# A two-attention and FFN block on 8 cores: where maxima are turned, when the down-weight tiles are built, and the order of the FFN rounds

## The edit

Seven pieces change. (1) In the first attention the turned maxima go into the free columns of the bank pair that the shifted scores will use, where they were in the banks of the values product, and the order of the stage is altered; four of its six down-weight tiles leave it, and the last tile there goes to bank 0. (2) Before the second attention only the first half of the first spread is made (banks 0 and 1), and the second query and key projections and the spread's other half follow behind the first scores. (3) The remaining 14 down-weight tiles sit in every second score step (from step 4 on), none behind the last score; VectorE takes its part of a tile one score later. (4) The tail behind the last score has a new order, with the moments between the last values products. (5) The FFN has two gate buffers; ScalarE computes the silu of later rounds before it splits the product of earlier ones, and two moments groups stand where four of five fillers were. (6) The table for silu is loaded ahead of the last heads' copy. (7) GpSimd waits for the masked x before its second chunk and not before its third.

```diff
 PAIR1_BANKS = (2, 4, 6)
-ORDER1 = [("s1", 0), ("v1", 0), ("s1", 1), ("turn1", 0), ("v1", 1), ("t1", 0), ("turn1", 1), ("s1", 2), ("t1", 1),
-          ("s1", 3), ("values1", 0), ("turn1", 2), ("t1", 2), ("values1", 1), ("turn1", 3), ("gen", 0), ("t1", 3),
-          ("values1", 2), ("gen", 1), ("gen", 2), ("values1", 3), ("gen", 3), ("proj", 0), ("proj", 1), ("gen", 4),
-          ("proj", 2), ("gen", 5), ("proj", 3)]
+ORDER1 = [("s1", 0), ("v1", 0), ("s1", 1), ("turn1", 0), ("v1", 1), ("t1", 0), ("s1", 2), ("turn1", 1),
+          ("values1", 0), ("t1", 1), ("s1", 3), ("turn1", 2), ("values1", 1), ("t1", 2), ("turn1", 3), ("values1", 2),
+          ("t1", 3), ("proj", 0), ("proj", 1), ("values1", 3), ("proj", 2), ("gen", 0), ("proj", 3), ("gen", 1)]
 GEN1 = sum(kind == "gen" for kind, _ in ORDER1)
 
 
-PAIRS1 = [(kind, arg, half) for kind, arg in ORDER1 if kind in ("s1", "t1", "gen") or (kind, arg) == ("proj", 0)
-          for half in range(2 if kind in ("s1", "t1") else 1)]
+PAIRS1 = [("t1" if kind == "turn1" else kind, arg, half) for kind, arg in ORDER1
+          if kind in ("s1", "turn1", "gen") and (kind, arg) != ("gen", GEN1 - 1) or (kind, arg) == ("proj", 0)
+          for half in range(2 if kind in ("s1", "turn1") else 1)]
 PROJ_BANK = PAIR1_BANKS[PAIRS1.index(("proj", 0, 0)) % len(PAIR1_BANKS)]
...
-def shifted_step(m, kt):
-    return 8 * (m // 2) + ((14, 16, 17, 20) if m % 2 else (10, 11, 13, 15))[kt]
-GENS = {9: (6, 7), 20: (8,), 23: (9,), 26: (10,), 29: (11,)}
-IDLES = {0: 3, 1: 1, 5: 1, 7: 1, 9: 1, 10: 2, 11: 2, 12: 2, 13: 2, 14: 2}
+SHIFTED = {0: (7, 9, 10, 12), 1: (11, 13, 14, 16)}
+VALUES = (13, 15, 17, 19)
+GENS = {4: (2,), 5: (3,), 6: (4,), 8: (5,), **{2 * i - 2: (i,) for i in range(6, IT)}}
+IDLES = {2: 2, 3: 1, 9: 2, 11: 1}
 
 
 def tensor_order():
 
-    after = {i: [] for i in range(STEPS + 8)}
-    spreads = [("spread", (1, 0)), ("spread", (1, 1)), ("v2", 0), ("v2", 2)] + \
-        [("spread", (g, side)) for g in (2, 3) for side in range(2)]
-    for i, step in enumerate(spreads):
-        after[1 + i].append(step)
+    after = {i: [] for i in range(STEPS + 16)}
+    for i, step in ((0, ("query", 1)), (1, ("key", 1)), (2, ("first", 0)), (3, ("spread", (1, 0))),
+                    (4, ("spread", (1, 1))), (5, ("v2", 0)), (6, ("v2", 2)), (7, ("spread", (2, 0))),
+                    (8, ("spread", (2, 1))), (11, ("spread", (3, 0))), (15, ("spread", (3, 1)))):
+        after[i].append(step)
     for m in range(NM - 1):
         after[CT * (m + 1)].append(("turn", m))
-    for g in range(NG - 1):
+    for g in range(NG):
         for kt in range(CT):
-            for m in (2 * g, 2 * g + 1):
-                i = shifted_step(m, kt)
-                after[i if i != STEPS else STEPS - 1].append(("shifted", (m, kt)))
-            after[8 * g + 15 + 2 * kt].append(("values", (g, kt)))
+            for e in range(2):
+                after[8 * g + SHIFTED[e][kt]].append(("shifted", (2 * g + e, kt)))
         if g < NG - 2:
-            after[8 * g + 23].append(("out", g))
+            after[8 * g + 21].append(("out", g))
+    for g in range(NG):
+        for kt in range(CT):
+            after[8 * g + VALUES[kt]].append(("values", (g, kt)))
     order = []
     for i in range(STEPS):
         order += [("score", 2 * i), ("score", 2 * i + 1)] + after[i]
         order += [("idle", PV2_BANK)] * IDLES.get(i, 0)
         order += [("gen", tile) for tile in GENS.get(i, ())]
-    order += [("turn", NM - 1), ("shifted", (5, 2)), ("values", (2, 1)), ("shifted", (6, 0)), ("shifted", (5, 3)),
-              ("gen", 12), ("values", (2, 2)), ("shifted", (6, 1)), ("gen", 13), ("values", (2, 3)), ("shifted", (6, 2)),
-              ("gen", 14), ("out", NG - 2), ("shifted", (6, 3)), ("gen", 15)]
-    order += [("moments", (n, 0, NG - 1)) for n in range(3)]
-    for kt in range(CT):
-        order.append(("shifted", (NM - 1, kt)))
-        if kt:
-            order.append(("values", (NG - 1, kt - 1)))
-    order += [("moments", (3, 0, NG - 1)), ("values", (NG - 1, CT - 1)), ("out", NG - 1)]
+    order += [("turn", NM - 1), ("shifted", (5, 3)), ("shifted", (6, 1)), ("values", (2, 2)), ("shifted", (6, 2)),
+              ("values", (2, 3)), ("shifted", (6, 3)), ("shifted", (7, 0)), ("shifted", (7, 1)), ("values", (3, 0)),
+              ("shifted", (7, 2)), ("values", (3, 1)), ("shifted", (7, 3)), ("out", NG - 2),
+              ("moments", (0, 0, NG - 1)), ("values", (3, 2)), ("moments", (1, 0, NG - 1)), ("values", (3, 3)),
+              ("moments", (2, 0, NG - 1)), ("out", NG - 1), ("moments", (3, 0, NG - 1))]
     return order + [("moments", (n, NG - 1, NG)) for n in range(EARLY_Z)]
...
 RING = [step for step in ORDER if step[0] in ("score", "turn", "out")]
-PAIRS = [step for step in ORDER if step[0] in ("spread", "v2", "shifted", "gen")]
+PAIRS = [step for step in ORDER if step[0] in ("first", "spread", "v2", "shifted", "gen")]
 PAIR_BANKS = (2, 4)
+def vector_order():
+    order, late = [], []
+    for step in ORDER:
+        if step[0] == "gen":
+            late.append([step, 1])
+        elif step in RING:
+            order.append(step)
+            if step[0] == "score":
+                for tile in late:
+                    tile[1] -= 1
+                order += [tile for tile, left in late if left == 0]
+                late = [tile for tile in late if tile[1]]
+    return order
+VECTOR_ORDER = vector_order()
...
         z = probs_flat[0][:, 0:2 * L].rearrange("p (b n) -> p b n", b=2)
-        gate = probs_flat[1][:, 0:2 * L].rearrange("p (g n) -> p g n", g=2)
+        gates = probs_flat[1][:, 0:4 * L].rearrange("p (b g n) -> p b g n", b=2, g=2)
...
         def pair1_bank(slot):
+            if slot == ("gen", GEN1 - 1, 0):
+                return 0
             return PAIR1_BANKS[PAIRS1.index(slot) % len(PAIR1_BANKS)]
...
             for c in range(CHUNKS):
-                if c == 2:
+                if c == 1:
                     pool.wait_ge(S["x1_masked"], LT)
...
             key_high(0)
-            query_high(1)
             act.wait_ge(S["picks_made"], 2)
             act.wait_ge(S["spread"], 1)
-            nc.scalar.activation(r(q2[:, 0:2, :]), psum[:, 0:2, :], ACT.Identity, bias=pick[:, PICKS * P:])\
+            nc.scalar.activation(r(q2[:, 0, :]), psum[:, 0, :], ACT.Identity, bias=pick[:, PICKS * P:])\
                 .then_inc(S["spread_act"], 1)
+            query_high(1)
             key_high(1)
+            def first_out(arg, bank):
+                nc.scalar.activation(r(q2[:, 1, :]), psum[:, bank, :], ACT.Identity, bias=pick[:, PICKS * P:])
+                nc.scalar.activation(r(k2[:, 1, :]), psum[:, bank + 1, :], ACT.Copy).then_inc(S["pair_out"], 1)
...
                 act.wait_ge(S["pair_filled"], i + 1)
-                {"spread": spread_out, "v2": values2_out, "shifted": exponents, "gen": weights_first}[kind](
+                {"first": first_out, "spread": spread_out, "v2": values2_out, "shifted": exponents, "gen": weights_first}[kind](
                     arg, PAIR_BANKS[i % 2])
                 if i in HEADS_OUT:
                     heads_out(HEADS_OUT[i])
+            nc.scalar.activation(warm[:], ones[:, 0:1], ACT.Silu)
             heads_out(NG - 1)
-            nc.scalar.activation(warm[:], ones[:, 0:1], ACT.Silu)
...
+            def silu(n):
+                act.wait_ge(S["gu_ready"], n + 1)
+                if n >= 2:
+                    act.wait_ge(S["inter_out"], n - 1)
+                bank = GU_BANKS[n % 2]
+                nc.scalar.activation(gates[:, n % 2], psum[:, bank:bank + 2, 0:L], ACT.Silu).then_inc(S["silu_out"], 1)
             z_copy(0)
             z_copy(1)
-            for n in range(NT):
-                act.wait_ge(S["gu_ready"], n + 1)
-                if n:
-                    act.wait_ge(S["inter_out"], n)
-                bank = GU_BANKS[n % 2]
-                nc.scalar.activation(gate[:], psum[:, bank:bank + 2, 0:L], ACT.Silu).then_inc(S["silu_out"], 1)
-                if n + 2 < NT:
-                    z_copy(n + 2)
+            silu(0)
+            z_copy(2)
+            silu(1)
+            z_copy(3)
+            def inter_high(n):
                 act.wait_ge(S["inter_out"], n + 1)
                 if n >= 2:
                     act.wait_ge(S["down_step"], n - 1)
                 nc.scalar.activation(r(inter_part(n, 0)), inter_psum(n), ACT.Copy).then_inc(S["inter_high"], 1)
+            inter_high(0)
+            for n in range(NT):
+                if n + 1 < NT:
+                    inter_high(n + 1)
+                if n + 2 < NT:
+                    silu(n + 2)
+                if n + 4 < NT:
+                    z_copy(n + 4)
...
                 dve.wait_ge(S["max1_turned"], g + 1)
-                nc.vector.tensor_scalar(query_max[:, g, :], psum[:, g % 2, 0:P], -1.0, None, ALU.mult)\
+                turned = psum[:, pair1_bank(("t1", g, 0)), L + P:]
```

(73 more changed lines are left out.)

## The computation

```python
def reference(x, cond, ...):                   # x 8 x 256 x 512, float32
    h = causal_conv(x, cond, conv_b)           # depthwise, 8 taps from cond
    q, k, v = heads(h @ qkv_w.T + qkv_b, 16)   # 16 heads of 32
    s = q @ k.T / sqrt(32) + slope * (pos_k - pos_q)
    x = x + softmax(where(causal, s, -1e9)) @ v @ out_w.T + out_b
    # second attention: over the 512 channels, 16 heads of 16 of the positions
    q2, k2, v2 = (W @ x for W in (Wq, Wk, Wv))
    s2 = (q2.T @ k2 / sqrt(16) + b) * mask + (1 - mask) * -1e30   # mask = cond
    y = softmax(s2) @ v2
    # FFN: the three weight matrices are cubic splines of control points
    gate_w, up_w, down_w = spline(gate_cp), spline(up_cp), spline(down_cp)
    return x + (silu(y @ gate_w.T) * (y @ up_w.T)) @ down_w.T
```

## Where the time went without the edit

| what | value |
|---|---|
| device time, median of 3 runs | 230.36 us (230.13 to 230.73) |
| the profiled execution's own time | 232.05 us |
| its span, slowest core (all cores) | 230.2 us (222.7 to 230.2) |
| busy in that span | PE 203.8 us (89%), DVE 112.1 (49%), ACT 88.0 (38%), POOL 92.3 (40%) |
| mean granted TensorE clock, by core | 0.926 (the slowest) to 0.970 |
| chain that ended last, by engine | PE 73%, DVE 15%, ACT 7%, issue 3% |
| VectorE, maxima of the second scores | 64 of 128x512, mean 680 ns |
| VectorE, masked copies of down-weight tiles | first 8 and last 8 apart; last 8 mean 734 ns |

### Profiler output for the unedited kernel

How to read it: one execution, slowest core, us unless ns; L and a number is a source line. 1 busy time by engine, 2 the same in 40 slices (tenths; PEclk the granted TensorE clock), 3 DMA queues, 4 the chain that set the end, 5 groups by cost and what they waited for, 6 DMA issues and landing times.

```text
span 230.2 us, 3351 instructions; the slowest of 8 cores (222.7 to 230.2 us)
## 1 busy us (share of the span) xinstructions
PE 203.8 (89%) x1364; PEld 103.3 (45%) x1364; DVE 112.1 (49%) x194; ACT 88.0 (38%) x128; POOL 92.3 (40%) x72
## 2 busy tenths in 40 slices
PE   8869998668599999999999979879898968999994
PEld 3458755546353344643333323232224254565772
DVE  2999153360564548685988835842113014222332
ACT  2870502202141143353466543455454563222420
POOL 0690193977999089997500014032026200000000
PEclk9999999997999999976999977975589999999999
DMA  4999999898181800000000000000000000000002
GB/s 84 295 301 333 330 263 264 219 293 283 79 238 41 271 1 0 0 1 1 0 4 1 1 0 4 1 0 3 0 0 3 0 3 0 3 0 0 1 3 91
DMA packets 8016, 19.66 MB, mean 85 GB/s; under 512 B 1856, under 2 KB 3392, under 8 KB 7360
## 3 DMA queue, kind: packets, MB, share of 16 engines
q1 hardware_dynamic: 4160, 10.81, 14.8%
q0 software_dynamic: 1872, 7.34, 10.8%
q10 hardware_dynamic: 1968, 1.29, 2.7%
HBM read 18.85 MB, written 0.52 MB: 84 GB/s over the span
## 4 chain that ended last, share of the span: by engine, by line
PE 73%; DVE 15%; ACT 7%; issue 3%; DMA 1%; ACTq 0%
PE psum L1042 8%; PE psum L895 8%; PE psum L788 5%; PE psum L1030 4%; PE psum L1108 4%; PE psum L1012 4%; DVE h L619 4%; DVE max L723 4%; PE psum L1074 3%; PE psum L1095 3%; PE psum L1109 3%; PE psum L1110 3%; PE psum L798 3%; PE psum L830 3%; PE psum L951 3%
## 5 line engine op out<-in xcount | busy, mean ns | idle before, releaser
L723 DVE TENSOR_REDUCE max<-psum 128x1 f32<-128x512 f32 x64 | 40.3, 680 | 7.1 <-PE psum L1012 6.6
L1012 PE MATMUL psum<-k,q 52*128 52x512 f32 x64 | 23.5, 566 | 3.7 <-DVE max L723 2.8
L450 POOL CAST wd_late<-full_late 128x1024 fp32r<-128x1024 f32 x4 | 4.1, 1037 | 52.4 <-DVE full_late L644 52.4
L561 ACT ACTIVATE probs<-psum 128x1024 f32<-128x1024 f32 x16 | 16.4, 1024 | 18.3 <-PE psum L1030 18.3
L1042 PE MATMUL psum<-probs,v 128*32 128x512 f32 x64 | 21.4, 755 | 1.2 <-ACT probs_odd L561 1.1
L895 PE MATMUL psum<-wd_basis,powers 64*128 64x512 f32 x64 | 21.0, 752 | 1.5 <-ACT probs L561 0.9
L420 POOL TENSOR_TENSOR chunk<-chunk 128x2048 f32<-128x2048 f32 x4 | 18.2, 4555 | 8.9 <-DVE o L700 6.2
L561 ACT ACTIVATE probs_odd<-psum 128x1024 f32<-128x1024 f32 x16 | 16.3, 1025 | 14.0 <-PE psum L1030 14.0
L1042 PE MATMUL psum<-probs_odd,v 128*32 128x512 f32 x64 | 21.5, 756 | 0.0
L1030 PE MATMUL psum<-q,k 54*128 54x512 f32 x64 | 17.9, 551 | 0.8 <-ACT probs_odd L561 0.4
L644 DVE COPY_PREDICATED full_late<-seg_words,psum 128x512 f32<-128x512 uint8 x8 | 5.9, 734 | 22.9 <-ACT full_late L507 22.9
(11 more groups left out here) (135 smaller groups left out, 364.0 us busy)
## 6 DMA issues: line engine op xcount, KB each, us to landing
chunk<-in_gu_points POOLq DMA_DIRECT2D x8, 512.0 KB, 7.3
qkv_w<-in_qkv_wT SPq DMA_DIRECT2D x4, 512.0 KB, 9.8
chunk<-in_gu_basis POOLq DMA_DIRECT2D x4, 512.0 KB, 5.7
qkv_w<-in_qkv_wT SPq DMA_DIRECT2D x1, 1024.0 KB, 17.0
v<-in_wd_points SPq DMA_DIRECT2D x1, 1024.0 KB, 18.8
z_table<-in_wd_coefs SPq DMA_DIRECT2D x1, 1024.0 KB, 21.7
powers<-in_wd_powers SPq DMA_DIRECT2D x1, 1024.0 KB, 23.7
out_w<-in_out_wT SPq DMA_DIRECT2D x1, 1024.0 KB, 31.9
```

What stands on the lines that cost most here:

```text
L561: nc.scalar.activation(odd_probs(kt) if m % 2 else even_probs(kt), psum[:, bank:bank + 2, :], ACT.Exp)\
L723: nc.vector.reduce_max(max2[:, m, e, t:t + 1], psum[:, bank, :], AX_X).then_inc(S["ring_read"], 1)
L1012: nc.tensor.matmul(psum[:, ring_bank(("score", s)), :], r(q2[rows, m, t * P:(t + 1) * P]), r(k2[rows, m, :]), start=True, stop=True).then_ ...
```

## Measured

Run time went down by 10.1%.

The kernel after took 210.88 us (median), the kernel before 230.55 us beside it; the ratio is 0.899, with a 95% interval of 0.891 to 0.907. In some executions the cores of a die show a lower granted clock and the time is longer, so the ratio is taken over the others alone (207.89 and 206.45 us after, 230.13 to 230.73 us before).

A forecast was written before the change was run, and what follows sets the result against it. The prediction took TensorE, busy for 89% of the span, to bound the changed stretches. Its terms, -7 -2 -5 -2 = -16 from 230.4 (the -5 being scoring steps +8 and tail -13), gave about 214.5 us, range 207 to 223.

The forecast's parts named there:

- First attention: First attention: two waits for VectorE's division go, four tiles (4.0 us) leave, shorter exponential waits appear: net -7 us.
- New waits of about 2 us: First attention: shorter waits for exponentials appear in place of the removed waits and tiles, about 2 us.
- Ahead of the second attention's scores: Before the second attention's scores: query and key projections move behind the first scores, two spreads are halved: -2 us.
- Scoring steps: Second attention's score steps: they take on eight tiles and both projections; from VectorE's maxima and masked copies, 8 us more.
- Tail: Behind the last score: four tiles and their copies leave, and tighter work keeps more of the clock: -13 us.
- FFN: In the FFN: two moment groups of 1.00 us replace fillers while TensorE waits for the gates: -2 us.
- The rival: Scoring steps become a three-engine chain at half clock, 17 us more, tail gains nothing: 236 us; chance of slower 0.10.

## Looking back

### Why the prediction was right in its direction, and which of its steps were mis-sized

The main cause of the measured gain, 230.55 to 210.88 us: work that stood by itself on TensorE's path was moved to where TensorE, ScalarE and VectorE had room for it, and the order of the work was mended where TensorE waited. Eight tiles of the down weights left the first attention and the tail for the steps of the second attention's scores. Put back into the tail, four of them made it 6.7 us longer (19.6 to 26.3), and the steps gave back 0.6 us. Left out of the steps altogether, all eight saved 1.4 us of a 203.2 us span. The first attention without its four tiles, in its old order, took 47.3 us at best, against 53.4 before. The rest of the gain is the order of the first attention (4.2 us at full clock), of the tail (about 2 us), of the projections ahead of the scores (1.6 us) and of the FFN (2.2 us); the last two are differences of before and after that no run took apart.

The time was forecast as 214.5 us and came out lower because two of five terms were too cautious and one too bold; one reason wasn't needed, and the clock, counted in the tail alone, brought its gain in the first attention and the steps too:

- **First attention, forecast -7 us, measured -10.4.** The forecast said that the waits of 2.60 and 2.43 us go because the turned maxima get banks of their own. The waits did go, but the banks aren't needed for it: with the maxima back in the old banks and the new order kept the stage took 43.6 us against 44.0, and no transpose waited. They waited before because a transpose of maxima stood right behind the values product whose division had to free the bank; in the new order two more pieces of TensorE work stand between at the first of them, and one at the second. With the old order and banks but without the four tiles the stage took 47.3 us at full clock against 43.1, with both waits back. Two sizes failed. New waits of about 2 us were counted against the 5.0 that go, and the order with its new wait of 1.27 us still brought 4.2, so they cost 0.8 net. And the clock was put at nothing: for the tiles 4.0 us of TensorE time was counted, and their removal, with the clock that the stage keeps, brought 53.4 - 47.3 = 6.1, about 1.6 of it clock (an estimate, from the granted clock of 0.97 over 53.4 us before).
- **Ahead of the second attention's scores, forecast -2, measured -1.6.** About right: the stretch went from 8.59 to 6.95 us on every core.
- **Scoring steps, forecast +8, measured +3.1 (+2.3 at best).** This is the term that failed most. It was sized from VectorE's maxima and copies, but VectorE isn't the floor: it still waits 10.1 us for TensorE at its maxima. TensorE had a little room: 5.9 of 62.7 us idle before on a core mostly at full clock, 3.9 of 65.0 after. The steps also lost 11 of 17 fillers of about 0.22 us. And before the change the clock sank in them (0.77 between 140 and 155 us on such a core; 0.95 over the steps), which it no longer does in their second half. That is about 3 us, an estimate from 0.05 of 62.2 us, so at full clock the work that moved in cost some 5 us. Without the eight tiles, the steps were 4.8 us shorter at full clock: 0.9 us for each of the four tiles in steps 4, 5, 6 and 8, and 0.3 for each of the four in steps 22 to 28, for about 1.0 us of TensorE time each.
- **Tail, forecast -13, measured -10.6.** The tiles were the main cause, as forecast, but the forecast also put the clock of 0.50 of one core's tail into the gain. That was one core's loss: seven of eight cores had a tail of 30.1 to 31.4 us before, the one that the forecast read 33.85. And three of eight cores still lost clock in the tail after the change (21.1, 21.1 and 23.9 us against 19.6). A forecast for the chip is better read from several cores.
- **FFN, forecast -2, measured -2.2.** Right in size: before, five fillers took 1.25 us and TensorE then waited 0.82 us for the first product's low part; two moments groups and one filler stand there now, and that wait is gone. The two gate buffers and ScalarE's new order, which came with it, were not tried alone.

The rival, that tiles between the shifted scores make a chain of three engines and let the clock sink to half throughout, did not come true: from 100 to 145 us the granted clock is 1.00 on every core of the kernel after, and in the steps only between 76 and 92 us did four cores lose some (0.79 on two of them). The opposite was seen. Without the eight tiles the median clock was 0.964 against 0.990, and on six of eight cores it fell to 0.50 among the last eight scores; with the last four tiles in the tail it did so on all eight; with all tiles in the steps on none of 24. The unchanged tail behind took 23.3 instead of 19.6 us without the eight tiles, though it took 21.1 in a run that has them all. With zero matmuls in the tiles' place the median clock was 0.991 on the cores that weren't at a low clock throughout, and the span 201.9 us, on another chip than the 201.8 with neither. The Trainium skill, "TensorE: Matmul & The Clock Gate", section "What's actually happening", says that the throttled state is the default and activity releases it; these runs agree as to activity, with the clocks just named. They don't settle which activity counts: at a clock of 0.81, five of eight cores fell to 0.50 around their last scores with the zero matmuls, and none with the tiles.

What stays open: about 2 us of the tail (two shifted scores and a values product moved into the steps) were not tried alone, nor the new banks of the turned maxima in the old order, and GpSimd's earlier wait for the masked x and the earlier load of the silu table were not tried either.

### What to carry to other kernels

Before a wait is put down to a buffer, look whether the work that frees it was simply issued too late: here another order removed the wait, and with that order the other buffer changed nothing. Work that isn't needed soon belongs into a stage where every engine it uses has gaps, and not into the stage behind the last such gap: the last four tiles cost 6.7 us in the tail and 1.2 us at full clock in the late scoring steps. Which steps matters too, since four other tiles cost 3.6 us in the early ones, nearly their whole TensorE time. The Trainium skill, "Perfetto Trace Analysis", section "Optimization Strategy", says that a kernel whose most contended engine changes over time may gain if such stretches are interleaved; this case agrees, with the 6.7 us by which the tail grew when four tiles went back.

### What the runs showed of the hardware

The weight tiles, real work, cost little more than the clock that their absence loses: no tiles, zero matmuls and tiles gave spans of 201.8, 201.9 and 203.2 us, at median clocks of 0.964, 0.991 and 0.990 (the zero matmuls on another chip, where the kernel before was 2 us shorter). The clock is lost where the work went missing: with the last four tiles out of the late steps it fell to 0.50 among the last eight scores on all eight cores (tiles put into the tail) and on six of eight (tiles left out), with them on none of 24. How much of the growth of the tail behind, from 19.6 to 23.3 us without the eight tiles, comes from that wasn't shown, as the same tail varies between 19.6 and 21.1 us where all tiles are in the steps.
